# Four 32-column groups for the sums of a pair of heads, and the next pair's maxima placed one slot sooner

**Profiler page.** One profiled execution on the slowest core, in us unless ns is written; L12 is line 12 of the kernel. 1 busy time (PEld: TensorE's weight loads), 2 busy tenths in 40 slices (PEclk: granted clock), 3 DMA queues, 4 the chain that ended last, 5 costly groups with the idle time before them and its releaser, 6 DMA issues.

```text
span 511.6 us, 7889 instructions; the slowest of 8 cores (507.5 to 511.6 us)
## 1 busy us (share of the span) xinstructions
PE 489.1 (96%) x2848; PEld 303.3 (59%) x2848; DVE 331.8 (65%) x597; ACT 242.2 (47%) x480; POOL 337.4 (66%) x273
## 2 busy tenths in 40 slices
PE   4899989999999999999999999999999899899997
PEld 4676455455555545555554555555454575789997
DVE  3678877567766876776787677678765114957342
ACT  1264454554455455445545544554545315466360
POOL 2249455795887789688878978977798837402100
PEclk8599989999999999999999999999999999999999
DMA  7600200001410010120001011000102100000001
GB/s 208 187 2 0 104 1 2 1 2 42 141 79 35 16 45 2 44 53 2 31 17 49 0 43 42 2 32 17 39 2 83 44 1 0 1 1 1 22 22 41
DMA packets 12326, 18.58 MB, mean 36 GB/s; under 512 B 5504, under 2 KB 9088, under 8 KB 11776
## 3 DMA queue, kind: packets, MB, share of 16 engines
q1 hardware_dynamic: 11344, 16.44, 10.7%
q10 hardware_dynamic: 944, 1.64, 1.0%
HBM read 12.66 MB, written 1.11 MB: 27 GB/s over the span
## 4 chain that ended last, share of the span: by engine, by line
PE 85%; DVE 7%; DMA 3%; ACT 2%; issue 2%; POOL 0%; ACTq 0%
PE O L706 22%; PE T L671 16%; PE M L438 10%; PE M L482 7%; PE T L676 5%; PE M L529 5%; PE M L555 5%; DVE mxp L1140 4%; PE T L555 3%; PE T L496 3%; DMA VS<-in_w_mod 2%; PE T L465 2%; PE M L412 1%; PE O L587 1%; ACT Pt L870 1%
## 5 line engine op out<-in xcount | busy, mean ns | idle before, releaser
L1018 POOL TENSOR_TENSOR acc<-acc,Pt 128x512 f32<-128x512 f32 x192 | 244.9, 1297 | 56.2 <-ACT Pt L870 46.4
L1140 DVE TENSOR_REDUCE mxp<-M 128x1 f32<-128x512 f32 x256 | 162.2, 685 | 75.1 <-PE M L482 74.8
L870 ACT ACTIVATE Pt<-T 128x512 f32<-128x512 f32 x256 | 134.8, 602 | 107.7 <-PE T L676 106.7
L706 PE MATMUL O<-Pt,Vp 128*64 128x512 f32 x512 | 123.2, 602 | 0.0
L706 PEld LDWEIGHTS O<-Pt,Vp 128*64 128x64 f32 x512 | 32.3, 136 | 59.1 <-issue 50.5
L482 PE MATMUL M<-k_high,q_high 64*128 64x512 f32 x256 | 62.1, 445 | 1.4 <-DVE k_low L1133 1.4
L1018 POOL TENSOR_TENSOR acc<-Pt 128x512 f32<-128x512 f32 x32 | 46.1, 1462 | 17.7 <-ACT Pt L870 17.7
L482 PEld LDWEIGHTS M<-k_high,q_high 64*128 64x128 f32 x256 | 30.5, 184 | 45.7 <-issue 20.4
L671 PE MATMUL T<-q_high,k_high 64*128 64x512 f32 x256 | 55.3, 410 | 0.0
L676 PE MATMUL T<-mrows,spread 64*128 64x512 f32 x256 | 53.2, 393 | 0.9 <-DMA mrows<-top 0.9
L671 PE MATMUL T<-q_high,k_low 64*128 64x512 f32 x256 | 53.1, 394 | 0.0
(11 more groups left out here) (172 smaller groups left out, 727.7 us busy)
## 6 DMA issues: line engine op xcount, KB each, us to landing
Vp<-VS SPq DMA_DIRECT2D x8, 512.0 KB, 3.1
rb<-inverse_sums SPq DMA_DIRECT2D x14, 256.0 KB, 4.1
w_sb<-in_w SPq DMA_DIRECT2D x2, 1024.0 KB, 8.8
xt<-in_x SPq DMA_DIRECT2D x2, 512.0 KB, 8.8
VS<-in_w_mod ACTq DMA_DIRECT2D x1, 1024.0 KB, 15.9
wp<-in_w_pair SPq DMA_DIRECT2D x8, 128.0 KB, 3.9
cos_sin<-in_rope SPq DMA_DIRECT2D x1, 1024.0 KB, 13.0
wo<-in_w_out SPq DMA_DIRECT2D x1, 1024.0 KB, 4.7
```

The lines of the kernel that those rows point to most:

```text
L706: mm = pe.matmul(OB[DH * h:DH * h + DH, :], Vp[u][:, k, DH * h:DH * h + DH], Pt[:, (2 * i + h) % P_RING, :], start=(k == 0), stop=(k == NT ...
L870: act.activation(Pt[:, j % P_RING, :], bank[:, :], ACT.Exp, scale=SCALE).then_inc(t_used, 1)
L1018: added = pool.tensor_tensor(sl, Pt[:, (j - 2 + h) % P_RING, :] if k == 1 else sl, Pt[:, (j + h) % P_RING, :], ALU.add)
L1140: dve.tensor_reduce(mxp[:, part, at, m % 2:m % 2 + 1], filled("max", p, n, h)[:, :], AX.X, ALU.max)\
```

**Timings so far.**

| what | before |
|---|---|
| time, median of 3 runs | 516.93 us (515.29 to 517.12) |
| profiled execution, its own time | 513.47 us |
| span of its slowest core (core 5) | 511.6 us |
| spans of all cores | 507.5 to 511.6 us |
| TensorE (PE) busy | 489.1 us (96%) |
| VectorE (DVE) busy | 331.8 us (65%) |
| ScalarE (ACT) busy | 242.2 us (47%) |
| GpSimd (POOL) busy | 337.4 us (66%) |
| chain that ended last, share of PE | 85% |

**Reference program.**

```python
h = layernorm(x) * (1 + ca) + sa
# attention, 16 heads of 64, 1024 tokens, fp32:
scores = einsum('bhqd,bhkd->bhqk', q, k) * scale
attn = softmax(scores, axis=-1)
out = einsum('bhqk,bhkd->bhqd', attn, v)
x = x + ga * (out @ w_out.T + residual)
# then a second modulated layernorm and an FFN (256 -> 1024 -> 256) with a small per-batch addition to its weights
```

**Patch.** The two sum units of a pair (slots 2 and 6; each one half of the queries, two heads, 64 columns of ones per head) become one unit at slot 6: four products, one for each half and head, each with 32 columns of ones, into four groups of 32 partitions of one PSUM bank. ScalarE copies one bank instead of two; SyncE spreads the sums with four DMAs of half a row instead of two of a whole row. `sums` is half as wide. In `MAX1`, the maxima of the next pair from the fourth to the eighth move to an earlier place: slots 21, 23, 25, 27, 28 become 20, 21, 23, 25, 27. The other lists (`STEP`, `FIRST`, `LAST`) follow, and so does VectorE's wait for `cs_in` (64 instead of 32 for each pair).

```diff
@@ constants and slots @@
+QUAD = 32
...
-MAX1 = [(slot, "max1", n) for n, slot in enumerate((13, 15, 17, 21, 23, 25, 27, 28, 29, 31))]
-SUM = [(2, "sum", 0), (6, "sum", 1)]
+MAX1 = [(slot, "max1", n) for n, slot in enumerate((13, 15, 17, 20, 21, 23, 25, 27, 29, 31))]
+SUM = [(6, "sum", 0)]
...
@@ SyncE, finish @@
-                sp.wait_ge(t_used, T_AT["sum", p, 1] + 1)
-                for h in range(2):
-                    sp.dma_start(cs[:, h, :], sums[DH * h:DH * h + 1, :]).then_inc(cs_in, 16)
+                sp.wait_ge(t_used, T_AT["sum", p, 0] + 1)
+                for part in range(4):
+                    half, h = part // 2, part % 2
+                    sp.dma_start(cs[DH * half:DH * half + DH, h, :], sums[QUAD * part:QUAD * part + 1, :])\
+                        .then_inc(cs_in, 16)
...
@@ TensorE, sum_rows @@
-            def sum_rows(p, half):
-
-                bank = t_bank("sum", p, half)
-                pe.wait_ge(add_done, ADDS * p + (half + 1) * ADDS // 2)
-                for h in range(2):
-                    mm = pe.matmul(bank[DH * h:DH * h + DH, :], ones[:, 0:DH],
+            def sum_rows(p):
+
+                bank = t_bank("sum", p, 0)
+                pe.wait_ge(add_done, ADDS * (p + 1))
+                for part in range(4):
+                    half, h = part // 2, part % 2
+                    mm = pe.matmul(bank[QUAD * part:QUAD * (part + 1), :], ones[:, 0:QUAD],
                                    acc[:, p % 2, h, half * HALF:(half + 1) * HALF], start=True, stop=True)
                 mm.then_inc(t_ready, 1)
...
@@ ScalarE, take_sum @@
-            def take_sum(p, half):
+            def take_sum(p):
 
                 if p:
-                    act.wait_ge(cs_in, 32 * p)
-                act.activation(sums[:, half * HALF:(half + 1) * HALF], filled("sum", p, half)[:, :], ACT.Copy)\
+                    act.wait_ge(cs_in, 64 * p)
+                act.activation(sums[:, :], filled("sum", p, 0)[:, :], ACT.Copy)\
                     .then_inc(t_used, 1)
```

More of the change, by code:

```diff
@@ L61 @@
 ROWS1, ROWS2 = [(30, "rows1", 0)], [(10, "rows2", 1)]
-STEP = MAX2[:1] + ROPE[:1] + SUM[:1] + LOW[:1] + MAX2[1:3] + ROPE[1:2] + SUM[1:] + LOW[1:2] + MAX2[3:] + INVERT + \
+STEP = MAX2[:1] + ROPE[:1] + LOW[:1] + MAX2[1:3] + ROPE[1:2] + SUM + LOW[1:2] + MAX2[3:] + INVERT + \
        ROPE[2:3] + ROWS2 + LOW[2:3] + MAX1[:1] + ROPE[3:] + LOW[3:] + MAX1[1:3] + NORMALISE + MAX1[3:9] + ROWS1 + MAX1[9:]
@@ L66 @@
 FIRST = OWN[:2] + ROPE[:1] + LOW[:1] + OWN[2:5] + ROPE[1:2] + LOW[1:2] + OWN[5:] + ROPE[2:3] + ROWS2 + LOW[2:3] + \
-        MAX1[:1] + ROPE[3:] + LOW[3:] + MAX1[1:3] + [(18, "v", V_LATE)] + MAX1[3:4] + [(22, "v", V_LATE + 1)] + \
-        MAX1[4:9] + ROWS1 + MAX1[9:]
+        MAX1[:1] + ROPE[3:] + LOW[3:] + MAX1[1:3] + [(18, "v", V_LATE)] + MAX1[3:5] + [(22, "v", V_LATE + 1)] + \
+        MAX1[5:9] + ROWS1 + MAX1[9:]
 OWN_LAST = [(slot, "max2", n) for n, slot in enumerate((0, 1, 3, 4, 5, 7), EARLY)]
-LAST = OWN_LAST[:2] + SUM[:1] + OWN_LAST[2:5] + SUM[1:] + OWN_LAST[5:] + \
+LAST = OWN_LAST[:5] + SUM + OWN_LAST[5:] + \
        [(None, "invert", 0), (10, "rows2", 1), (None, "normalise", 0), (19, "column", 0), (22, "inverse", 0),
@@ L273, in build @@
         obuf, cos_sin = shared([("obuf", [P, QUARTERS, TPQ, D], f32)], [("cos_sin", [P, 2, S], f32)])
-        h3_l, sums = shared([("h3_l", [P, 2, KD, QT], f32r)], [("sums", [P, S], f32)])
+        sums, h3_l = shared([("sums", [P, HALF], f32)], [("h3_l", [P, 2, KD, QT], f32r)])
         h3_h, Vp0 = shared([("h3_h", [P, 2, KD, QT], f32r)], [("Vp0", [P, NT, P], f32)])
@@ L638, in work @@
                     elif what == "sum":
-                        sum_rows(p - 1, n)
+                        sum_rows(p - 1)
                     elif what == "column":
@@ L877, in _ @@
                             elif what == "sum":
-                                take_sum(p - 1, n)
+                                take_sum(p - 1)
                             else:
@@ L1011, in _ @@
                     elif p > 1:
-                        pool.wait_ge(t_ready, T_AT["sum", p - 2, 1] + 1)
+                        pool.wait_ge(t_ready, T_AT["sum", p - 2, 0] + 1)
                     for h in range(2):
@@ L1146, in invert @@
             def invert(p):
-                dve.wait_ge(cs_in, 32 * (p + 1))
+                dve.wait_ge(cs_in, 64 * (p + 1))
                 dve.reciprocal(rc[:, :, :], cs[:, :, :]).then_inc(inv_done, 1)
```

**Estimate beforehand.** TensorE was taken to bound the kernel inside the pairs: 516.9 - 4.9 (sums) - 3.9 (maxima) = 508.1 us, and 508.8 us with a little kept back by VectorE and the fourfold copy of the sums; range 506.0 to 515.0 us.

**Effect.** The kernel now needs 1.1% less time.

The changed kernel takes 512.25 us (median of 4 runs, 509.78 to 513.87) against 517.02 us before (4 runs, 515.29 to 520.61): ratio 0.9891, 95% interval 0.9844 to 0.9937, so faster by about 1.1%. In the two longest of its four runs (513.87 and 513.62 us) two cores were granted a lower TensorE clock than the rest, in the profiled one through its last 80 us; the other two took 510.88 and 509.78 us.

The account below looks back on a forecast made before the run.

Parts of the forecast that it names:

- the sums: Sum units ahead of a pair's values products: one unit instead of two saves 0.7 us per pair, 4.9 us over seven.
- the maxima: Transposition of a pair's first maxima: VectorE's last small reduction ready in time, about 0.55 us in each of seven pairs, 3.9 us.
- four groups stream side by side: In the new sum unit: four products on 32 columns cost the same 0.91 us as two on 64, saving 0.91 us per pair.
- four one after another: Rival at the sum unit: 4 x 0.85 = 3.4 us, time about 525 us; slower by over 0.5% had chance 0.09.
- two by two: Rival at the sum unit: groups stream in twos, the sums gain nothing, time about 514 us; no chance of its own.
- one more change of shape: Between sums and values, which no longer share a shape: costs 0.10 us, set against the 0.91 us saved per pair.
- VectorE keeping some back: First ten slots of a pair: VectorE is close behind TensorE, so 0.7 us of the 0.8 us is counted.
- The neighbours at slots 20 and 21: Units of maxima newly next to each other: should cost little, as they stand apart like 28 and 29 did; no size given.

**Why the prediction was right on the sums and wrong on the maxima.**

**The main cause of the gain.** One sum unit of four 32-column products takes the place of two sum units of two 64-column products. With this part alone the kernel took 509.94 us against 517.4 us (ratio 0.9857, interval 0.9828 to 0.9885), and a middle pair 44.08 us against 44.82 us. That is 5.2 us in seven pairs. The length of the units does not explain the rest of these 7.5 us: 1.9 us of it stand in the last pair, where TensorE kept its full clock on all eight cores, and why it did is open (last section). The earlier maxima alone changed nothing that the times can tell: ratio 1.0007, interval 0.9976 to 1.0039.

**Do four groups stream side by side?** The prediction assumed so, with the same 0.91 us as two; they do, in 1.00 us. The rivals, four one after another (3.4 us, an estimate) or two by two (twice 0.91 us), fall with it. The Trainium skill, "TensorEngine Tiling (Array Packing)", section Tiling Modes, lists 128x32 as a mode of four tiles that work independently; this trace agrees, with the eight records of the unit in 1.00 us.

**What the new shape costs.** The prediction took 0.10 us for the one more change of shape between sum and values. Measured: the sum unit 0.09 us longer (0.91 to 1.00 us), and the values 0.05 us longer at either place, because no sum of their own shape stands before them any more (1.82 to 1.87 us; behind every other unit the values products take 1.87 us in both kernels): 0.19 us in all, 0.09 us more than predicted. The same section of the Trainium skill says that a change of tiling mode drains the engine. The trace agrees in so far as a unit behind a change of shape takes longer (0.33 us to the next start, against 0.23 us elsewhere, for one of the maxima); how much of the 0.19 us is such a drain no run separates.

**VectorE keeping some back.** The prediction held back 0.1 us of each pair for it. No such loss shows: of 0.91 us, 0.72 us are left by the prices above. That this is the 0.7 us that was predicted is luck in part: the 0.1 us that was held back without need paid for the 0.09 us that the new shape costs more.

**The maxima: the step that failed.** The prediction took the wait ahead of the transposition of the next pair's first maxima for a wait for VectorE's last small reduction, and counted its end as 0.55 us won in each of seven pairs, 3.9 us. Its first half is right: moving the reduction's last big input one slot sooner took the wait away (0.93 to 0.33 us). The error was to count a wait that is gone as time won, without following the result to its next reader. The transposed maxima go through ScalarE and a DMA to the row product of the next pair's first block. ScalarE copied them 0.31 us after the transposition before and 0.88 us after it now, behind the exponentials of the blocks that TensorE had just finished: counted from the unit ahead of the transposition, the copy stayed where it was (1.24 and 1.21 us). The row product, whose data had come in time before, now comes earlier in TensorE's order and waits for it. Scores and row product of that block take 0.45 us longer (0.93 to 1.38 us). That this wait is what gave the gain back is shown by issuing the row product one block later in the changed kernel: the wait went away, and a middle pair fell from 44.06 to 43.59 us, the kernel to 507.85 us (ratio to before 0.9814). That ScalarE's order of work is what holds the row back is read from the trace; no run moved the copy.

**The neighbours at slots 20 and 21.** Two units of maxima now stand in slots next to each other. The prediction said that this should cost little; it costs 0.11 us in a pair (0.33 to 0.44 us from the second of them to the values products). With the row's 0.45 us, 0.04 us are left of the 0.60 us won at the transposition.

**The time.** 508.8 us was forecast, 506.0 to 515.0 us, and 512.25 us measured. The sum had 4.9 us for the sums and 3.9 us for the maxima; measured are 0.72 us times seven, 5.0 us, for the sums and 0.04 us times seven, 0.3 us, for the maxima. The time lies within the range because the range was wide: 508.8 + 3.9 = 512.7 us, the forecast without the maxima, lies in it too. Beside that the cores had gains and losses in TensorE's clock that no term of the sum held: a fall in the last pair on fewer cores, and a lower clock on two cores in two of the four runs, in the profiled one behind the last pair. How far these cancel in the slowest core's time is not shown.

**What to carry to other kernels.**

A wait that goes away is worth only what the next reader of its result can use: follow the result from the engine that was late through every copy and DMA to where it is read, and look whether that reader had any slack. Here the row of maxima had its way behind the exponentials of the last score blocks, through the copy and the DMA, so that a sooner start at one station moved the wait to the other end; there, issuing its reader one block later brought 0.47 us per pair. Small products with few distinct output columns can be stacked into column groups: four 128x32 fp32 products with 512 moving columns took 1.00 us, two 128x64 ones 0.91 us.

**What the runs showed of the hardware that was not expected.**

TensorE's clock falls in the last pair. From the timeline of TensorE in the kernel before (core 5), and the windows of the same stretch (busy us of each engine, then granted clock):

```profile
402.63 1.94 PE L706 MATMUL O<-Pt,Vp 128*64 128x512 f32 x8
406.13 1.92 PE L506 MATMUL M<-ones,acc 128*128 128x1 f32 x16 [1.57 <-POOL acc L1018]
407.98 0.65 PE L671 MATMUL T<-q_high,k_high 64*128 64x512 f32 x2
408.42 0.63 PE L671 MATMUL T<-q_low,k_high 64*128 64x512 f32 x2
```

```profile
404.00:408.00 4.00, 2.43 (x22) 1.88 (x18) 0.87 (x1) 0.60 (x1) 4.00 (x3) 1.00 0.01 2
408.20:411.60 3.40, 3.40 (x18) 2.19 (x16) 0.09 (x1) 1.08 (x2) 1.22 (x2) 0.50 0.00 0
```

Behind a wait for GpSimd of 1.57 us and 16 products of one column each, the granted clock is 0.50 (1.2 GHz), and score products that follow each other at 0.23 us elsewhere take 0.43 us. In the one profiled execution of each kernel, seven of the eight cores of the kernel before show this fall, and five of eight with the earlier maxima alone; two of eight in the changed kernel, none with the sums alone, two with the later row product. In the changed kernel the last pair, up to its last values product, took 46.8 to 46.9 us on the six cores without it and 48.4 to 48.5 us on the two with it. From the start of the last record of the values products to the 16 products it is 1.05 to 1.14 us in all five kernels (on three cores of the kernel before, the one shown among them, 1 us longer), so why the fall is rarer in the three kernels with the four-group sums is open; no run was made for it. The mean of the last pair went from 49.10 to 47.26 us, by 1.84 us; the sums and the row product would give 0.27 us there (0.72 us won less 0.45 us of waiting). The rest, about 1.6 us of a core's gain, goes with this fall and with the longer wait in those three cores.
